# Attention input stage and stores of a macaron transformer block: earlier layer-norm row work, one square on another engine, stores on another queue

## The chip, the cores and the metric

One Trainium2 chip, all 8 of its cores. Each core runs the same program on its own 2 of the 16 sequences, and the cores never talk to each other. The metric is device time in microseconds (us) of the slowest core, so less is better.

A core has five engines with an in-order instruction stream each: TensorE (PE, matmuls; its weight loads are shown as PEld), VectorE (DVE), ScalarE (ACT), GpSimd (POOL) and SyncE (SP). They meet only at semaphores. DMAs are issued from the streams of SP, ACT and POOL.

## The reference, cut to what matters

```python
x = x + 0.5 * ffn(layernorm(x))      # "f1" in the kernel
x = x + attention(layernorm(x))      # 16 heads of 64, causal, softmax
x = x + 0.5 * ffn(layernorm(x))      # "f3"

layernorm: (x - mean) / sqrt(var + 1e-5)          over the 1024 features
ffn:       h = relu(x W_fc^T)^2; y = h W_proj^T; 5 spiking steps over y,
           mem = 0.9*mem + y - reset; result = mean number of spikes
x: [16, 2048, 1024] float32
```

A core has 2 sequences of 2048 tokens.

## The kernel before

Activations are kept feature-major: a tile is 256 tokens, stored as 8 chunks `dk` of 128 features (partitions) by 256 tokens. A core has 16 such tiles, 8 per sequence. Three phases run one behind the other, with a barrier (`kb.barrier`) over all engines and DMAs between them: `emit_ffn(... "f1")`, `emit_attn()`, `emit_ffn(... "f3")`. Between phases the residual goes through DRAM (`x1t`, `x2t`).

There is no scheduler. `KB.op`, `KB.mm` and `KB.dma` append each operation to its engine's stream in the order of the Python code, and derive the semaphore waits from the buffers that it reads and writes. So the place of a call in the code is its place on its engine. `KB.mm` also puts a drain of TensorE ahead of a matmul now and then (`_maybe_drain`), by how many columns went to how few PSUM banks.

**The layer norm** (`emit_ln_parts`, L339 to L424) comes in seven parts, so that they can be woven into other work:

- `a1_mms`: 8 float32 matmuls of `x` against a column of ones into PSUM bank 6 (sum of x). Names: `pw<-ax,c_onesc`.
- `a2_pre`: the square of the tile, 128x2048, on ACT (L354) or, called with "vector", on DVE (L359).
- `a2_mms`: 8 matmuls of the square against ones into bank 7. Names: `pw<-axsq,c_ones`.
- `b_pre`: five DVE operations on one row of 256 (L370 to L382), then Ln and Exp on ACT (L385, L388; this is the reciprocal root), then one DVE product (L392). Names: `arw` (`f1rw`, `f3rw` in the feed-forward phases).
- `b_mms`: two float32 matmuls that spread the two rows over 128 partitions, into banks 6 and 7; the trace shows them as 4 instructions. Names: `pw<-arw,c_onesf`.
- `b_post`: one DVE copy of both from PSUM (L405).
- `stage_c`: per chunk `dk` a DVE product (L415) and a DVE subtraction (L418), 16 operations in all. Each chunk has a buffer mark of its own, so that matmuls that need chunk 0 can start when chunk 0 is there.

**Attention, input stage** (`emit_attn`, L771 to L883): per sequence the weights are loaded and cast, then a loop `st` over 8 tiles computes q, k and v. `a_ln(0)` makes the first normalised tile ahead of the loop. Inside the loop body, with `stg` the parts of the layer norm of tile `st + 1`, the order is:

1. q: two groups of 32 matmuls (`pw<-alnx,awq`) and 4 ACT evictions each (L840); k the same.
2. `a1_mms`, `a2_pre("vector")`, `a2_mms` of the next tile.
3. v for the first 128 tokens (`scl` = 0): 16 matmuls of 512 columns (`pw<-awv,alnx`), 2 bias matmuls (`pw<-abvb,c_onesr`), and one ACT copy out of banks 4 and 5 (L872, `av<-pw`). Then the same for `scl` = 1, in the same two banks.
4. `b_pre`, `b_mms`, `b_post`, `stage_c` of the next tile, and `a_load(st + 2)` on SP.

There are 7 passes with a next tile per sequence, so 14 on a core.

**Attention, core** (L980 to L1236): a loop `qs` over 4 blocks of 512 queries; inside it 8 head pairs `p`. Scores go on PE (L192 form), exponentials on ACT (`ae<-pw,s_negc,c_f`, L1033 and L1043), the causal mask on DVE (L1058), and the product with v on PE (`pw<-ae,av`). When the 8 pairs are done, the output projection runs on PE (`pw<-awvo,awo`), 8 ACT evictions follow (L1208, `ao<-pw,c_bo`), each with two DVE additions into the residual halves `ax0`, `ax1` (L1216), and both halves are stored to `x2t` by two DMAs of 1 MB each. They are issued from POOL. The next block's score matmuls and exponentials follow right behind in the streams of PE and ACT. Behind the fourth block comes the barrier.

**Feed-forward phases** (`emit_ffn`, L426): `wfc` and `wpr` are loaded from POOL's and ACT's queue. In f3 these loads are 8 DMAs of 1 MB from each queue; the 8 of ACT stand ahead of every other ACT instruction of the phase. Then three tiles of `x` are loaded from SP, and the layer norm of tile 0 runs by itself: `kb_mms(a1m()); a2p(); kb_mms(a2m()); bpre_f(); ...` (L539). For the later tiles its parts are woven into the matmul rounds, with the square on DVE.

`emit_ln` (L332) is defined and called nowhere.

Of the kernel before, what the change touches and what calls it, by code (L numbers as in the profile page):

```python
# [239 lines left out]
def build_nc(S=S_FULL, detect_races=False, debug_outputs=False):  # L240
# [41 lines left out]
    kb = KB()  # L282
# [3 lines left out]
    def mksbuf(stack, name, shape, dt):  # L286
        t = stack.enter_context(nc.sbuf_tensor(name, shape, dt))
        bufs[name] = Buf(name)
        return t

    def B(n):
        return bufs[n]

    with top:
# [33 lines left out]
        def kb_mms(lst):  # L328
            for o, l, rr, nc_, pb, st_, sp, rd in lst:
                kb.mm(o, l, rr, nc_, pb, start=st_, stop=sp, reads=rd)  # L330

        def emit_ln(xt_t, xn, lnx_t, lnxn, xsq_t, xsqn,  # L332
                    ab_t, abn, rows_t, rowsn, tmp_t, tmpn):
            a1m, a2p, a2m, bpre, bmms, bpost, c = emit_ln_parts(
                xt_t, xn, lnx_t, lnxn, xsq_t, xsqn, ab_t, abn,
                rows_t, rowsn, tmp_t, tmpn)
            kb_mms(a1m()); a2p(); kb_mms(a2m()); bpre(); kb_mms(bmms())
            bpost(); c()

        def emit_ln_parts(xt_t, xn, lnx_t, lnxn, xsq_t, xsqn,  # L340
                          ab_t, abn, rows_t, rowsn, tmp_t, tmpn):
# [83 lines left out]
        def emit_ffn(src_dram, dst_dram, first, tag):  # L425
# [8 lines left out]
            if first:  # L434
              with ExitStack() as st2:
                stg = mksbuf(st2, tag + "wst", [128, 2 * F4], F32)
# [43 lines left out]
            else:  # L480
                for j in range(8):
                    kb.dma("gpsimd",
                           wfc.ap().rearrange("p (c n) -> p c n",
                                              c=8)[:, :, j * 512:
# [51 lines left out]
            for j in range(min(3, nt)):  # L536
                load_tile(j)
            a1m, a2p, a2m, bpre_f, bmms_f, bpost_f, c_f = ln_stages(0)
            kb_mms(a1m()); a2p(); kb_mms(a2m()); bpre_f(); kb_mms(bmms_f())  # L539
            bpost_f(); c_f()  # L540
            pending_spike = [None]


# [195 lines left out]
        def emit_attn():  # L739
# [24 lines left out]
            for b in range(BL):  # L764
# [50 lines left out]
                for st in range(nst):  # L815
                    stg = a_ln_parts(st + 1) if st + 1 < nst else None
# [30 lines left out]
                    if stg is not None:  # L847
                        kb_mms(stg[0]())
                        stg[1]("vector")
                        kb_mms(stg[2]())  # L850
                    for scl in range(2):
                        sc = st * 2 + scl
                        for dk in range(8):
                            for hf in range(2):
                                kb.mm(PB[4 + hf][:, 0:512],
                                      lnxv[:, dk * 256 + scl * 128:
                                          dk * 256 + scl * 128 + 128],
                                      wvb[:, dk * 1024 + hf * 512:
                                          dk * 1024 + (hf + 1) * 512],
                                      512, B(f"pb{4 + hf}"),  # L860
                                      start=(dk == 0), stop=False,
                                      reads=(B(f"awv{b}c{dk}"),
                                             bufs.setdefault(
                                                 f"alnx{st % 2}d{dk}",
                                                 Buf(f"alnx{st % 2}"
                                                     f"d{dk}"))))
                        for hf in range(2):
                            kb.mm(PB[4 + hf][:, 0:512], c_onesr[:],
                                  c_bvb[:, hf * 512:(hf + 1) * 512], 512,
                                  B(f"pb{4 + hf}"), start=False, stop=True,  # L870
                                  reads=(B("abvb"), B("c_onesr")))
                        kb.op("scalar", lambda e, sc=sc: e.copy(  # L872
                            v_buf.ap().rearrange(
                                "p (a c) -> p a c", c=65)[
                                :, sc * 16:(sc + 1) * 16, 0:64],
                            PW[2][:, 0:1024].rearrange(
                                "p (a c) -> p a c", c=64)),
                            reads=(B("pb4"), B("pb5")),
                            writes=(B("av"),))
                    if stg is not None:  # L880
                        stg[3]()
                        kb_mms(stg[4]())
                        stg[5]()  # L883
                        stg[6]()
                    if st + 2 < nst:
# [3 lines left out]
                                         c=65)[:, :, 64:65], 1.0),  # L889
# [113 lines left out]
                for qs in range(nqs):  # L1003
# [220 lines left out]
                                      reads=(B(f"ax{half}"), aob),  # L1224
                                      writes=(B(f"ax{half}"),))
                    for half in range(2):
                        kb.dma("gpsimd",
                               d_x2t[b, :, qs * 512 + half * 256:
                                     qs * 512 + (half + 1) * 256].rearrange(
                                   "(c p) n -> p c n", p=128),  # L1230
                               x_in[half].ap().rearrange(
                                   "p (c n) -> p c n", c=8),
                               reads=(B(f"ax{half}"),))
# [20 lines left out]
            for n in [k2 for k2 in bufs if k2.startswith("alnx")]:  # L1254
                del bufs[n]

        emit_ffn(d_xt, d_x1t, first=True, tag="f1")
        emit_attn()
        emit_ffn(d_x2t, d_out, first=False, tag="f3")

        with ExitStack() as semstack:
# [54 lines left out]
```

How the kernel before makes its waits and increments, by code:

```python
            def body(eng):  # L220
                for o in kb.eng[engname].ops:
                    for sem, val in o.waits:
                        eng.wait_ge(sem.h, val)
                    inst = o.fn(eng)
                    for sem, val in o.incs:
                        inst.then_inc(sem.h, val - sem._last)
                        sem._last = val
                for q, pool in kb.dma_sems.items():
                    if q == engname:
                        for dsem in pool:
                            if dsem.n > 0:
                                eng.wait_ge(dsem.h, dsem.n)
```

## Time and profile before

| | us |
|---|---|
| median of 2 runs | 5642.16 (5638.68 to 5645.64) |
| the profiled execution, its own time | 5642.93 |
| its span on the slowest core (core 3) | 5641.1 |
| spans of all cores | 5628.7 to 5641.1 |
| mean granted TensorE clock, core 3 | 0.823 |

| stage on core 3 | from | to | us |
|---|---|---|---|
| f1 with its weight loads | 0 | 1599.0 | 1599.0 |
| attention, first sequence: weights, q/k/v, bound | 1599.0 | 2162.8 | 563.8 |
| attention, first sequence: core | 2162.8 | 2912.8 | 749.9 |
| attention, second sequence, whole | 2912.8 | 4227.5 | 1314.7 |
| f3 with its weight loads | 4227.5 | 5641.1 | 1413.6 |

How to read it: the time that is compared is the execution's own (5642.93 here); the span goes from the first to the last instruction of the core and is 1.8 us shorter. Busy shares say little by themselves, since the stages have different limits, so the rows below are of single stretches. PEclk is the granted TensorE clock as a share of its full 2.4 GHz; 0.50 is 1.2 GHz. In a timeline row the numbers are start, length, engine, line, operation, `out<-in`, shapes and count; in square brackets the idle time of the engine just before, and who ended it. "PEq", "ACTq", "SPq" are the sequencers, which wait, branch and issue DMAs.

### The profile page before, as it was taken

What the parts mean: (1) busy time and instruction counts of PE and PEld (TensorE: products, weight loads), DVE (VectorE), ACT (ScalarE), POOL (GpSimd) and SP (SyncE); (2) the same over time, 40 slices, a digit from 0 to 9 for tenths busy, and PEclk for the clock granted to TensorE, in tenths of its full rate; (3) what the DMA queues carried; (4) which work ended last, traced back from release to release, by engine and by line L of the source; (5) the groups of instructions that cost most, each with busy time, mean ns of one, the idle gap of its engine ahead of it and who ended that gap; (6) DMA issues with size and microseconds to landing.
All of it is one profiled execution on the core that took longest, in us unless ns stands there. A gap on an engine that the chain in (4) does not pass through costs nothing.

```text
span 5641.1 us, 65993 instructions; the slowest of 8 cores (5628.7 to 5641.1 us)
## 1 busy us (share of the span) xinstructions
PE 3818.6 (68%) x24194; PEld 2246.7 (40%) x24194; DVE 2173.2 (39%) x3207; ACT 1995.0 (35%) x2419; POOL 59.4 (1%) x90
## 2 busy tenths in 40 slices
PE   0188888888807763666645773566665888888885
PEld 0066666666603321111112330121213666666664
DVE  0135545545432244322222225322221545554555
ACT  1133333333302212555731221456651333333333
POOL 0000000000000000000000000000000000000000
PEclk9999999999958875677767885666777999999997
DMA  4600000000030001010021001000004000000000
GB/s 166 214 16 31 16 31 31 16 31 31 16 112 23 23 1 45 30 30 30 1 82 53 23 8 45 30 30 1 30 17 140 21 26 31 31 16 31 31 16 23
DMA packets 129017, 222.38 MB, mean 39 GB/s; under 512 B 3760, under 2 KB 102064, under 8 KB 126656
## 3 DMA queue, kind: packets, MB, share of 16 engines
q1 hardware_dynamic: 99840, 100.67, 5.6%
q0 software_dynamic: 17408, 75.56, 3.8%
q10 hardware_dynamic: 11456, 41.95, 2.3%
q8 instruction: 201, 3.29, 0.2%
q14 instruction: 112, 0.92, 0.1%
HBM read 151.05 MB, written 67.11 MB: 39 GB/s over the span
## 4 chain that ended last, share of the span: by engine, by line
PE 39%; DVE 26%; ACT 16%; issue 10%; DMA 8%; DVEq 1%; ACTq 1%; POOL 0%; POOLq 0%; SPq 0%
PE pw L188 37%; ACT ae L1033 5%; ACT f3xbf L698 2%; ACT f1xbf L698 2%; DVE f3m L694 2%; DVE f1m L694 2%; DVE f1m L689 2%; DVE f3m L689 2%; PE pw L192 2%; DMA astg<-wq 2%; DVE s_cden L922 2%; ACT ae L1043 1%; DVE awvu L1135 1%; DMA f1wst<-wfc 1%; DVE ae L1058 1%
## 5 line engine op out<-in xcount | busy, mean ns | idle before, releaser
L188 PE MATMUL pw<-f3lnx,f3wfc 128*128 128x256 bf16 x4096 | 883.8, 284 | 91.6 <-ACT f3h L622 74.4
L188 PE MATMUL pw<-f1lnx,f1wfc 128*128 128x256 bf16 x4096 | 881.0, 283 | 92.0 <-ACT f1h L622 74.3
L188 PE MATMUL pw<-f3h,f3wpr 128*128 128x256 bf16 x4096 | 866.6, 281 | 0.2
L188 PE MATMUL pw<-f1h,f1wpr 128*128 128x256 bf16 x4096 | 864.5, 281 | 0.3
L188 PE MATMUL pw<-ae,av 128*65 128x512 bf16 (+3 forms) x1664 | 458.3, 381 | 521.3 <-DVE ae L1058 206.3
L1033 ACT ACTIVATE ae<-pw,s_negc,c_f 128x1024 bf16<-128x1024 f32 x448 | 527.1, 1202 | 314.4 <-PE pw L192 240.7
L188 PEld LDWEIGHTS pw<-f3lnx,f3wfc 128*128 128x128 bf16 x4096 | 407.0, 101 | 173.4 <-issue 119.8
L188 PEld LDWEIGHTS pw<-f1lnx,f1wfc 128*128 128x128 bf16 x4096 | 406.0, 101 | 173.1 <-issue 120.4
L188 PEld LDWEIGHTS pw<-f3h,f3wpr 128*128 128x128 bf16 x4096 | 409.4, 100 | 133.8 <-issue 72.0
L188 PEld LDWEIGHTS pw<-f1h,f1wpr 128*128 128x128 bf16 x4096 | 409.1, 100 | 133.0 <-issue 70.5
L188 PEld LDWEIGHTS pw<-ae,av 128*65 128x65 bf16 x1664 | 152.3, 128 | 763.7 <-issue 751.5
L1058 DVE TENSOR_TENSOR ae<-ae,c_mask 128x128 bf16<-128x128 bf16 x512 | 114.4, 225 | 733.3 <-ACT ae L1033 574.8
L622 ACT ACTIVATE f3h<-pw 128x512 bf16<-128x512 f32 x256 | 151.9, 593 | 628.4 <-PE pw L188 628.1
L622 ACT ACTIVATE f1h<-pw 128x512 bf16<-128x512 f32 x256 | 151.9, 593 | 624.7 <-PE pw L188 624.4
L192 PE MATMUL pw<-aq,ak 64*128 64x512 bf16 (+3 forms) x1280 | 274.1, 444 | 2.7 <-issue 2.7
L188 PE MATMUL pw<-f1x,c_onesc 128*1 128x256 f32 x256 | 77.6, 390 | 245.0 <-DMA f1x<-xt 244.9
L188 PE MATMUL pw<-alnx,awq 128*128 128x256 bf16 x1024 | 190.3, 334 | 74.7 <-DVE alnx L418 51.1
L698 ACT ACTIVATE f3xbf<-f3m 128x2048 bf16<-128x2048 f32 x64 | 122.1, 1908 | 208.4 <-DVE f3m L694 208.4
L698 ACT ACTIVATE f1xbf<-f1m 128x2048 bf16<-128x2048 f32 x64 | 122.1, 1908 | 207.9 <-DVE f1m L694 207.9
L192 PEld LDWEIGHTS pw<-aq,ak 64*128 64x128 bf16 x1280 | 59.2, 97 | 300.2 <-issue 292.1
L1043 ACT ACTIVATE ae<-pw,s_negc,c_f 128x768 bf16<-128x768 f32 (+2 forms) x192 | 146.7, 776 | 80.5 <-PE pw L192 65.8
L188 PEld LDWEIGHTS pw<-alnx,awq 128*128 128x128 bf16 x1024 | 106.6, 114 | 164.6 <-issue 139.6
(148 smaller groups left out, 4223.5 us busy)
## 6 DMA issues: line engine op xcount, KB each, us to landing
ax<-x1t SPq DMA_DIRECT2D x32, 1024.0 KB, 7.4
f1x<-xt SPq DMA_DIRECT2D x16, 1024.0 KB, 5.5
x1t<-f1x SPq DMA_DIRECT2D x16, 1024.0 KB, 4.4
x2t<-ax POOLq DMA_DIRECT2D x16, 1024.0 KB, 7.4
f3x<-x2t SPq DMA_DIRECT2D x16, 1024.0 KB, 5.3
out<-f3x SPq DMA_DIRECT2D x16, 1024.0 KB, 4.5
f1wst<-wfc POOLq DMA_DIRECT2D x4, 2048.0 KB, 8.7
f1wst<-wfc ACTq DMA_DIRECT2D x4, 2048.0 KB, 8.2
```

The costliest lines, as they stand in the source:

```text
L188: sp=stop: eng.matmul(o, l, r, start=st, stop=sp))
L192: eng.matmul(o, l, r, start=st, stop=sp, tile_position=tp))
L622: e.activation(a, PW[0][:, pair * 512:(pair + 1) * 512], AF.Relu),
L689: xbf=xbf: e.scalar_tensor_tensor(mb[:], mb[:], 0.9, xbf[:], OP.mult, OP.subtract),
L694: yb=yb: e.tensor_tensor(mb[:], mb[:], yb[:], OP.add),
L698: mb=mb: e.activation(xbf[:], mb[:], AF.Sign),
L922: e.tensor_reduce(s_cden[0:1, 4 + pp:5 + pp], PB[pbk][0:1, 0:512], AX, OP.max),
L1033: ep=ept, b=b: e.activation(ep[:, 0:1024], PW[par2][:, 0:1024], AF.Exp, bias=s_negc[:, b:b + 1], scale=c_f32[:, 0:1]),
L1043: ep=ept, b=b: e.activation(ep.rearrange("p (c n) -> p c n", c=2)[:, :, u0:512], PW[par2].rearrange("p (c n) -> p c n", c=2)[:, :, u0:512] ...
L1058: ep=ept: e.tensor_tensor(ep[:, off:off + 128], ep[:, off:off + 128], c_mask[:], OP.mult),
L1135: e.tensor_copy(wvu[hh * 64:(hh + 1) * 64, 0:512], PB[4 + hh][0:64, 0:512]),
```

## The change

Three edits.

1. The layer norm of tile 0 in f1 and in f3 takes its square on DVE instead of ACT (`a2p("vector")`). The same edit in `emit_ln` reaches no instruction, and `a_ln` in attention keeps its square of tile 0 on ACT.
2. In the q/k/v loop `b_pre` (`stg[3]`) is issued ahead of the v matmuls, and `b_mms` (`stg[4]`) between the two halves of v. `b_post` and `stage_c` stay behind both halves in the code; on DVE nothing stands between them and `b_pre`.
3. The `x2t` stores go from POOL's queue to ACT's.

```diff
@@ emit_ffn
             a1m, a2p, a2m, bpre_f, bmms_f, bpost_f, c_f = ln_stages(0)
-            kb_mms(a1m()); a2p(); kb_mms(a2m()); bpre_f(); kb_mms(bmms_f())
-            bpost_f(); c_f()
+            kb_mms(a1m()); a2p("vector"); kb_mms(a2m()); bpre_f()
+            kb_mms(bmms_f()); bpost_f(); c_f()
@@ emit_attn
                         kb_mms(stg[0]())
                         stg[1]("vector")
                         kb_mms(stg[2]())
+                        stg[3]()
                     for scl in range(2):
...
+                        if scl == 0 and stg is not None:
+                            kb_mms(stg[4]())
                     if stg is not None:
-                        stg[3]()
-                        kb_mms(stg[4]())
                         stg[5]()
                         stg[6]()
@@ emit_attn
                     for half in range(2):
-                        kb.dma("gpsimd",
+                        kb.dma("scalar",
                                d_x2t[b, :, qs * 512 + half * 256:
```

On PE, at the v matmuls of every tile that has a next one (`awv` is the v weight, `abvb` the bias, `arw` the two rows of the layer norm, `awq` and `awk` the weights of q and k of the next tile):

```order
 L188 MATMUL pw<-awv,alnx 128x512 x16
 L188 MATMUL pw<-abvb,c_onesr 128x512 x2
+L188 MATMUL pw<-arw,c_onesf 128x256 x2
 L188 MATMUL pw<-awv,alnx 128x512 x16
 L188 MATMUL pw<-abvb,c_onesr 128x512 x2
-L188 MATMUL pw<-arw,c_onesf 128x256 x2
 L188 MATMUL pw<-alnx,awq 128x256 x64
 L188 MATMUL pw<-alnx,awk 128x256 x64
```

The pair of row matmuls has moved from behind the second half of v to between the halves.

On ACT, at the same place (`av` is the copy of v out of PSUM, `arw` the Ln and the Exp of the row; the lines of the new kernel are one higher from here on):

```order
 L840 ACTIVATE aq<-pw,c_bq 128x256 x8
 L840 ACTIVATE ak<-pw,c_bk 128x256 x8
-L872 CAST av<-pw 128x16x64 x2
 L385 ACTIVATE arw<-arw 1x256
 L388 ACTIVATE arw<-arw,c_f 1x256
+L873 CAST av<-pw 128x16x64 x2
```

Ln and Exp now stand ahead of both copies instead of behind them.

On ACT, where one block of 512 queries ends and the next begins, of the changed kernel (`aden` and `arc` are the Ln and Exp of the last pair's denominators, `ao` the evictions of the output projection, `ae` the exponentials of the next block):

```order
L1142 ACTIVATE aden<-aden 1x1024
L1146 ACTIVATE arc<-aden,c_f 1x1024
L1209 ACTIVATE ao<-pw,c_bo 128x512 x8
L138 DMA x2t<-ax 128x8x256 x2
L1034 ACTIVATE ae_0<-pw,s_negc,c_f 128x1024 x5
L1044 ACTIVATE ae_0<-pw,s_negc,c_f 128x2x384
```

and of the kernel before:

```order
L1141 ACTIVATE aden<-aden 1x1024
L1145 ACTIVATE arc<-aden,c_f 1x1024
L1208 ACTIVATE ao<-pw,c_bo 128x512 x8
L1033 ACTIVATE ae_0<-pw,s_negc,c_f 128x1024 x5
L1043 ACTIVATE ae_0<-pw,s_negc,c_f 128x2x384
```

The two stores, which were the only work of POOL there, now stand between the evictions and the next block's exponentials.

## Rows read from the trace of the kernel before

**Rows 1.** Busy time by stretch: from, to, length, busy of each engine, clock, DMA.

```profile
1688.70:2055.53 366.83, 277.94 (x1508) 146.48 (x1508) 90.19 (x182) 81.90 (x157) 0.00 (x0) 0.88 0.06 18
...
3002.22:3366.62 364.40, 274.59 (x1508) 145.03 (x1508) 90.19 (x182) 81.90 (x157) 0.00 (x0) 0.89 0.06 18
```

**Rows 2.** Timeline, one pass from v of a tile to q of the next.

```profile
1858.31 4.18 PE L188 MATMUL pw<-awv,alnx 128*128 128x512 bf16 x16
...
1860.11 0.28 DVE L382 TENSOR_SCALAR arw<-arw 1x256 f32<-1x256 f32 x1
...
1863.12 1.02 ACT L872 CAST av<-pw 128x1024 bf16<-128x1024 f32 x1 [7.15 <-PE pw L188]
...
1864.28 4.17 PE L188 MATMUL pw<-awv,alnx 128*128 128x512 bf16 x16 [1.25 <-ACT av L872]
...
1868.38 0.60 PE L188 MATMUL pw<-abvb,c_onesr 1*128 1x512 bf16 x2
...
1870.04 0.41 ACT L385 ACTIVATE arw<-arw 1x256 f32<-1x256 f32 x1
...
1871.71 1.81 PE L188 MATMUL pw<-arw,c_onesf 1*128 1x256 f32 x4 [2.73 <-DVE arw L392]
...
1875.52 3.79 PE L188 MATMUL pw<-alnx,awq 128*128 128x256 bf16 x16 [2.00 <-DVE alnx L418]
```

**Rows 3.** Timeline of PE, the row matmuls of another pass.

```profile
1730.78 1.10 PE L188 MATMUL pw<-arw,c_onesf 1*128 1x256 f32 x4 [2.73 <-DVE arw L392]
```

**Rows 4.** Busy time by stretch, 2 us in the pass of rows 2.

```profile
1873.00:1875.00 2.00, 0.52 (x2) 0.00 (x0) 1.16 (x3) 0.00 (x0) 0.00 (x0) 0.50 0.00 0
```

**Rows 5.** End of v's first half to end of q: two of 14 passes, their sum.

```profile
1815.52:1843.06 27.54, 19.41 (x86) 9.54 (x86) 10.11 (x19) 4.92 (x9) 0.00 (x0) 0.75 0.12 39
...
3319.75:3344.96 25.21, 16.38 (x86) 8.28 (x86) 7.91 (x18) 4.92 (x9) 0.00 (x0) 0.86 0.00 1
sum 377.82, PE 252.62 PEld 126.38 DVE 137.11 ACT 68.79 POOL 0.00; mean PE 18.04 PEld 9.03 DVE 9.79 ACT 4.91 POOL 0.00
```

**Rows 6.** Timeline, from one block of queries to the next.

```profile
2295.18 1.43 DVE L1216 TENSOR_TENSOR ax<-ax,ao 128x256 f32<-128x256 f32 x4 [0.21 <-ACT ao L1208]
2295.65 2.30 ACT L1033 ACTIVATE ae<-pw,s_negc,c_f 128x1024 bf16<-128x1024 f32 x2
2296.84 1.79 POOL L138 DMA_DIRECT2D x2t<-ax  x2 [140.45 <-DVE ax L1216]
...
2296.99 0.59 PE L188 MATMUL pw<-ae,av 128*65 128x512 bf16 x2 [3.27 <-ACT ae L1033]
```

**Rows 7.** DMA issues by queue: time in ns, min/median/max, first and last start.

```profile
L138 SPq DMA_DIRECT2D x1t<-f1x x16: 359/366/367, 390.0 to 1593.0; - x16
...
L138 ACTq DMA_DIRECT2D f3wpr<-wprb x8: 366/3247/6969, 4227.7 to 4278.1; - x8
```

**Rows 8.** Timeline, the end of attention and its barrier.

```profile
4216.36 1.43 DVE L1216 TENSOR_TENSOR ax<-ax,ao 128x256 f32<-128x256 f32 x4 [0.21 <-ACT ao L1208]
4218.66 1.76 POOL L138 DMA_DIRECT2D x2t<-ax  x2 [240.33 <-DVE ax L1216]
4227.55 13.07 SPq L138 DMA_DIRECT2D f3x<-x2t  x3
4227.69 55.95 ACTq L138 DMA_DIRECT2D f3wpr<-wprb  x8
```

**Rows 9.** Timeline, layer norm of tile 0 in f3.

```profile
4245.53 6.32 PE L188 MATMUL pw<-f3x,c_onesc 128*1 128x256 f32 x16 [31.18 <-DMA f3x<-x2t]
...
4283.74 1.91 ACT L354 ACTIVATE f3xsq<-f3x 128x2048 bf16<-128x2048 f32 x1 [66.81 <-DMA f3wpr<-wprb]
...
4290.03 0.42 ACT L385 ACTIVATE f3rw<-f3rw 1x256 f32<-1x256 f32 x1 [4.38 <-DVE f3rw L382]
```

**Rows 10.** Timeline, layer norm of tile 0 in f1.

```profile
244.88 6.57 PE L188 MATMUL pw<-f1x,c_onesc 128*1 128x256 f32 x16 [244.88 <-DMA f1x<-xt]
```

**Rows 11.** Groups by line: the square on DVE.

```profile
L359 DVE TENSOR_TENSOR f1xsq<-f1x 128x2048 bf16<-128x2048 f32 x15 | 34.3, 2285 | 0.0
```

More of the change, by code:

```diff
@@ L336, in emit_ln @@
                 rows_t, rowsn, tmp_t, tmpn)
-            kb_mms(a1m()); a2p(); kb_mms(a2m()); bpre(); kb_mms(bmms())
-            bpost(); c()
+            kb_mms(a1m()); a2p("vector"); kb_mms(a2m()); bpre()
+            kb_mms(bmms()); bpost(); c()
         def emit_ln_parts(xt_t, xn, lnx_t, lnxn, xsq_t, xsqn,
```

## The prediction, made before the changed kernel ran

> **What bounds the kernel now.** I read the page first, then busy time by stretch, then timelines of single stretches, since the three edits touch only a few places. The feed-forward phases are dense matmul work, and the change touches them only at their first tile. The two q/k/v loops last 366.8 and 364.4 us, PE is busy in three quarters of them at a mean granted clock of 0.88 and 0.89, DVE in a quarter [rows 1]. So PE sets the pace there but is not full, and the reader should ask what it waits for between two tiles.
>
> One pass of the timeline answers that [rows 2]. v's first half starts at 1858.31. After it PE waits 1.25 us for ACT to copy v out of banks 4 and 5, then v's second half runs from 1864.28 to 1868.98. Only then do Ln and Exp of the next tile's row run on ACT (1870.04), behind the second copy in ACT's stream, although the last DVE operation before them ended at 1860.39. PE stands idle for 2.73 us, runs the row matmuls, waits 2.00 us more for the first normalised chunk, and then takes q's first 32 matmuls at the pace at which DVE makes chunks. So a chain of Ln, Exp, one DVE product, the row matmuls, one DVE copy and 16 DVE operations runs behind v, though its inputs were there 8 us before v ended. The granted clock falls with it: 0.50 in the stretch from 1873 [rows 4].
>
> **Edit 2, the row work beside v.** I take the stretch from the end of v's first half to the end of q, once in each of the 14 passes with a next tile; they sum to 377.82 us, a mean of 26.99 [rows 5]. The shortest, 25.21 us at clock 0.86, splits into 1.25 (wait for the copy) + 4.70 (v's second half, 1864.28 to 1868.98) + 2.73 (PE waits for the row) [rows 2] + 1.10 (row matmuls at full clock) [rows 3] + the rest, 25.21 - 9.78 = 15.43 (DVE copy, chunks, q).
>
> After the change Ln can start when the five row operations are done, 1860.4. Ln 0.41, Exp 0.51 and the DVE product 0.41 with their handoffs took 1.67 us in the old place (1870.04 to the row matmuls at 1871.71) [rows 2]; I allow 2.0. The row is ready at 1862.4, before v's first half ends at 1863.0. So the row matmuls go straight behind the first half, and their 1.10 us lie in the 1.25 us in which PE waits for the copy anyway. DVE copies and makes chunks while PE runs v's second half. The stretch becomes 1.10 + 15.43 = 16.53 us: 8.68 us less. v's second half ends 1.25 + 4.70 = 5.95 us into it; nearly all of q's first 32 matmuls then still have to be issued. At full clock a matmul of 512 columns takes 4.18 / 16 = 0.26 us [rows 2] and one of 256 half of that, so 32 x 0.13 = 4.2 us, and they could end 10.1 us in. DVE's first chunk comes 1.10 + 2.00 = 3.1 us in and each further one about 1.0 us later (four chunks' matmuls took 3.79 us at DVE's pace [rows 2]), the eighth therefore at 10.1 us. DVE and PE are level there, and the 15.43 us hold. 14 x 8.68 = 121.5 us.
>
> The clock comes on top. The 14 stretches hold 377.82 - 14 x 25.21 = 24.9 us more than the shortest would make; the one at 27.54 us ran at 0.75 instead of 0.86 [rows 5]. If PE no longer stops for 2.73 and 2.00 us, part of that is gone; but q's first group still runs in drips, and the clock may drop behind it. I take 15 of 24.9 us. Bounds of edit 2: if the row matmuls don't fit in the copy's wait, 14 x (8.68 - 1.10) = 106 us; with all of the clock, 146 us. I take 121.5 + 15 = 136.5.
>
> **Edit 3, the stores on ACT.** Six of the eight store pairs (blocks 0 to 2 of both sequences) have exponentials behind them. Now the first exponential starts at 2295.65 while DVE's last additions run until 2296.61, and PE waits for that exponential (its next matmul is at 2296.99 after 3.27 us idle); POOL issued the stores beside it [rows 6]. After the change ACT has to wait for the last addition, 0.96 us, and issue the second store, 0.37 us by SP's row for the same shape of transfer [rows 7], plus two handoffs of 0.1: 1.5 us each. Behind the waiting store stand the exponentials, and behind these PE's value products, so it counts in full: 6 x 1.5 = +9.3 us. Bounds: 6 x 0.96 = 5.8, and if both issues were as slow as the slowest on ACT's queue, 6.97 us [rows 7], 6 x 14.9 = 89; I take the SP row, since those slow issues stood in a queue of eight and these are two in an empty one.
>
> The other two pairs stand ahead of a barrier. The last addition ends at 4217.79, POOL's stores begin at 4218.66 and take 0.88 us each to issue, and the barrier opens at about 4227.5 [rows 8]. From ACT the second store would be issued at about 4217.95 instead of 4219.54: 1.6 us earlier, twice, -3.2 us. Bounds 0 and, with a faster landing, -3 each. Here the Trainium skill, "DMA: Bandwidth & Descriptors", section "Issuing engines are not separate DMA queues", says that all queues run on the same 16 DMA engines and that another issuing engine only saves the time to initiate. By that rule the landing stays as it is and the issue is all that is won; no row of before has this store on another queue.
>
> **Edit 1, the first square on DVE.** In f3 the sum matmuls end at 4251.9, but ACT can square only at 4283.74, when the last of its 8 weight DMAs has been issued; Ln follows at 4290.03 [rows 9]. DVE is free from the barrier on and would square in 2.29 us [rows 11] while PE sums. But Ln and Exp still stand behind the same 8 DMAs on ACT. So Ln moves to 4283.74 and no further: -6.3 us, not the 32 us that the wait seems to offer. What is late next is ACT's own queue. In f1 the 16 sum instructions take 6.57 us [rows 10] and cover a square of 2.29 us as they covered ACT's: 0.
>
> **Sum.** Against the profiled execution: 5642.9 - 136.5 + 9.3 - 3.2 - 6.3 = 5506.2, so 5506 us, or 2.4% less; that execution lies 0.8 us above the median of the runs shown, which changes nothing.
>
> **Rivals.**
>
> A, the cover of v is thinner than I think. If the clock sits at 1.2 GHz in v's second half and q's first group, v's half takes up to twice 4.70 us and q's 32 matmuls 8.3 us; q's second group with its evictions takes what is left of the 15.43 us behind the chunks, 15.43 - 2.0 - 8 x 1.0 = 5.4. The stretch would be 1.25 + 9.4 + 8.3 + 5.4 = 24.4 us instead of 16.5. Against 26.99 that leaves 2.6 us per pass, 37 us in all: 5606. For it: the clock does fall to 0.50 in this stretch [rows 4]. Against it: it falls after PE's stop, which goes away.
>
> B, the stores hold ACT. With the slow issues of rows 7 the price is 89 instead of 9.3 us: 5586.
>
> C, slower than before, by the clock alone. Denser but broken matmul work could keep the granted clock at its lower level over the q/k/v loops. Between two stretches of rows 5, 0.11 of clock costs 2.33 us in 26, that is 21.2 us per unit of clock. Down from 0.88 to 0.50 over both loops (731 us [rows 1]) costs 0.38 x 21.2 x 731/26.2 = 225 us: 5731, slower than before though still within 2%. The gain of the forecast is used up, and the kernel slower, from a mean of 0.88 - 0.38 x 137/225 = 0.65 on. The Trainium skill, "TensorE: Matmul & The Clock Gate", section "A second HAM failure mode: psum-queue depth-cycling", tells of a kernel whose short idle times between groups of matmuls made the clock swing between its two levels. The trace agrees only in that both levels occur in one pass [rows 4].
>
> D, edit 2 does nothing, because Ln or the row matmuls wait for something that I missed: 5642.9 - 0.2 = 5643.
>
> **Chances.** Forecast 0.78, A 0.10, B 0.05, C 0.03, D 0.04. A measurement of this kernel can tell about 2%, that is 5529 and 5755. The forecast's own range is 5485 (146 us from edit 2, 5.8 lost on ACT, landing faster) to 5535 (106 us, 1.5 us more per store pair): of its 0.78 about 0.02 lies above 5529. So faster 0.76, within 2% 0.23 (A, B, D, 0.02 of the forecast and 0.02 of C), slower by over 2% 0.01 (the rest of C, with k and v slowed too). The range reaches a little toward A and B: 5480 to 5550.
>
> **What would show it.** In the new profile Ln of a pass stands before the first copy of v, and PE's idle time ahead of the row matmuls (2.73 us now) is near zero; the 14 stretches sum to about 240 us (377.8 - 136.5); the q/k/v loops last about 298 us each. PE waits about 4.8 us instead of 3.27 for the first value product of a block. In f3 Ln follows at once behind the last weight DMA of ACT. I am wrong if a stretch is over 20 us with the row early (A), if a store on ACT takes over 1 us to issue (B), if the loops' clock is under 0.8 (C), or if PE still idles ahead of the row matmuls (D).

## The result, and the profile after

The changed kernel takes 0.9788 of the time before, 95% interval 0.9757 to 0.9819: 2.1% less. It is clearly faster; whether by a full 2% the interval leaves open. Its executions, without those of the next paragraph, took 5519.88 to 5552.20 us, all but one of them under 5527; the profiled one took 5522.82 us. Forecast were 5506 us, with a range of 5480 to 5550.

Some executions, of nearly every kernel here, show the cores of one die or of both at a lower granted clock and take some per cent longer; times and ratios leave those out where a kernel has others, and where a kernel's profile is such a one (edit 1 alone, edit 3 alone), the numbers below are those of its other die, cores 4 to 7.

The page's head, its first part and its clock row (share by 40 slices, in tenths), of the changed kernel:

```profile
span 5521.3 us, 65970 instructions; the slowest of 8 cores (5503.9 to 5521.3 us)
...
PE 3782.3 (69%) x24194; PEld 2246.4 (41%) x24194; DVE 2177.6 (39%) x3209; ACT 1990.1 (36%) x2417; POOL 45.2 (1%) x74
...
PEclk9999999999968975667767975667778999999998
```

The shares hardly tell anything: an edit that touches 14 passes out of a whole program is to be read by stage. The same two loops as in [rows 1], by the same view:

```profile
1689.96:1990.58 300.62, 254.06 (x1508) 144.80 (x1508) 90.20 (x182) 82.37 (x157) 0.00 (x0) 0.95 0.07 22
...
2946.06:3246.85 300.79, 254.50 (x1508) 144.54 (x1508) 90.20 (x182) 82.36 (x157) 0.00 (x0) 0.94 0.07 22
```

The lengths fell from 366.83 and 364.40 to 300.62 and 300.79 us with the same instruction counts; the clock rose from 0.88 and 0.89 to 0.95 and 0.94. PE's busy time fell too, 277.94 to 254.06 us, for the same 1508 matmuls, fewer of them at the lower clock. What is left idle is 46.6 us instead of 88.9.

One pass, the one that answers to [rows 2], in the timeline:

```profile
1836.04 0.28 DVE L382 TENSOR_SCALAR arw<-arw 1x256 f32<-1x256 f32 x1
1836.41 0.41 ACT L385 ACTIVATE arw<-arw 1x256 f32<-1x256 f32 x1 [4.89 <-DVE arw L382]
...
1837.53 0.41 DVE L392 TENSOR_TENSOR arw<-arw 1x256 f32<-1x256 f32 x1 [1.21 <-ACT arw L388]
1837.99 0.60 PE L188 MATMUL pw<-abvb,c_onesr 1*128 1x512 bf16 x2
1838.43 1.02 PE L188 MATMUL pw<-arw,c_onesf 1*128 1x256 f32 x4
1838.68 1.01 ACT L873 CAST av<-pw 128x1024 bf16<-128x1024 f32 x1 [1.25 <-PE pw L188]
1839.56 0.69 DVE L405 COPY aab<-pw 128x512 f32<-128x512 f32 x1 [1.62 <-PE pw L188]
1839.84 3.89 PE L188 MATMUL pw<-awv,alnx 128*128 128x512 bf16 x16 [0.39 <-ACT av L873]
...
1844.47 2.87 PE L188 MATMUL pw<-alnx,awq 128*128 128x256 bf16 x24
...
1847.80 0.60 PE L188 MATMUL pw<-alnx,awq 128*128 128x256 bf16 x4 [0.46 <-DVE alnx L418]
...
1851.55 4.69 PE L188 MATMUL pw<-alnx,awq 128*128 128x256 bf16 x29 [0.20 <-ACT aq L840]
```

Ln starts 0.1 us behind the last row operation of DVE (the bracket names L382 as what ended ACT's idle time); before, it waited for v. The row matmuls follow v's bias matmuls with no bracket at all, so PE did not wait; v's second half waits 0.39 us for the copy instead of 1.25. DVE copies at 1839.56 and makes its chunks beside v, so that q begins with 24 matmuls in a row and meets DVE's pace only in the last eight. But the last row still lasts 4.69 us for 29 matmuls, 0.16 us each; the 24 above took 0.12 each. The clock shows why: 2 us of q's first group, and 2 us of q's second group.

```profile
1846.00:1848.00 2.00, 1.54 (x14) 1.03 (x12) 1.58 (x5) 0.00 (x0) 0.00 (x0) 1.00 0.00 0
...
1852.00:1854.00 2.00, 2.00 (x11) 1.40 (x10) 0.00 (x0) 0.00 (x0) 0.00 (x0) 0.50 0.42 141
```

Before, the clock fell twice in this pass. The fall that [rows 4] showed, behind the waits for the row and for the first chunk, is gone. A second one stood in q's second group already, behind four short waits for q's evictions (`<-ACT aq L840`), which no row shown so far has. Of the kernel before:

```profile
1885.63 4.96 PE L188 MATMUL pw<-alnx,awq 128*128 128x256 bf16 x29 [0.30 <-ACT aq L840]
```

```profile
1887.00:1889.00 2.00, 2.00 (x12) 1.34 (x11) 0.00 (x0) 0.00 (x0) 0.00 (x0) 0.50 0.01 3
```

This second fall is what stayed. Before, these 29 matmuls took 4.72 to 4.99 us in 10 of the 14 passes and 3.33, at full clock, in the other four; now they take 4.38 to 4.99 in 13 and 3.33 in one. On the other cores they were slow in 4 to 9 passes before and are in 13 or 14 now. The stretches of [rows 5], two of 14 and their sum:

```profile
1838.59:1856.23 17.64, 14.94 (x86) 8.54 (x85) 9.69 (x18) 4.10 (x7) 0.00 (x0) 0.90 0.18 59
...
2979.43:2996.07 16.64, 14.76 (x86) 8.52 (x85) 9.70 (x18) 4.10 (x7) 0.00 (x0) 0.90 0.20 64
...
sum 246.43, PE 208.60 PEld 119.58 DVE 131.35 ACT 57.26 POOL 0.00; mean PE 14.90 PEld 8.54 DVE 9.38 ACT 4.09 POOL 0.00
```

At a block boundary, which answers to [rows 6]:

```profile
2232.79 1.43 DVE L1217 TENSOR_TENSOR ax<-ax,ao 128x256 f32<-128x256 f32 x4 [0.21 <-ACT ao L1209]
2233.96 1.01 ACTq L138 DMA_DIRECT2D x2t<-ax  x2
2235.13 2.30 ACT L1034 ACTIVATE ae<-pw,s_negc,c_f 128x1024 bf16<-128x1024 f32 x2 [1.77 <-DVE ax L1217]
...
2236.48 1.04 PE L188 MATMUL pw<-ae,av 128*65 128x512 bf16 x2 [5.15 <-ACT ae L1034]
```

Read it by distances from DVE's last four additions: the first exponential starts 2.34 us after they begin, 0.47 before; PE is idle for 5.15 us, 3.27 before. At the last block and the head of f3, which answer to [rows 8, 9]:

```profile
4107.10 1.43 DVE L1217 TENSOR_TENSOR ax<-ax,ao 128x256 f32<-128x256 f32 x4 [0.21 <-ACT ao L1209]
4108.27 1.00 ACTq L138 DMA_DIRECT2D x2t<-ax  x2
4116.48 8.15 SPq L138 DMA_DIRECT2D f3x<-x2t  x3
4116.78 58.95 ACTq L138 DMA_DIRECT2D f3wpr<-wprb  x8
...
4132.13 2.29 DVE L359 TENSOR_TENSOR f3xsq<-f3x 128x2048 bf16<-128x2048 f32 x1 [23.61 <-DMA f3x<-x2t]
...
4175.83 0.41 ACT L385 ACTIVATE f3rw<-f3rw 1x256 f32<-1x256 f32 x1 [68.17 <-DMA f3wpr<-wprb]
```

From the last additions to the barrier's end it is 9.4 us instead of 11.2. In f3 DVE squares while PE sums, and Ln still starts 43.7 us after the square does, 0.1 us behind the last of ACT's eight weight loads.

The whole, as medians over the cores of each stage's length (f3 head: from the barrier to the first weight matmul). Single edits are in it already, for the sections below:

| us | before | after | edit 2 alone | edit 3 alone | edit 1 alone | stores on SP | other banks | all three |
|---|---|---|---|---|---|---|---|---|
| first q/k/v loop | 364.7 | 299.5 | 298.8 | 365.4 | 362.8 | 299.2 | 244.5 | 243.7 |
| second q/k/v loop | 362.5 | 301.8 | 298.1 | 362.8 | 363.4 | 300.1 | 246.2 | 246.0 |
| first attention core | 737.8 | 745.1 | 738.4 | 742.5 | 739.6 | 739.2 | 745.4 | 737.9 |
| second attention core | 737.9 | 745.2 | 739.6 | 745.5 | 737.5 | 737.5 | 744.5 | 737.1 |
| end of a sequence's last block to barrier, both | 25.7 | 22.3 | 25.7 | 22.6 | 26.1 | 23.3 | 22.5 | 23.2 |
| f3 head | 68.1 | 62.4 | 66.6 | 71.5 | 65.8 | 62.3 | 60.5 | 22.1 |
| f3 matmuls | 1343.0 | 1339.7 | 1342.3 | 1339.7 | 1341.0 | 1340.9 | 1340.5 | 1343.2 |
| span | 5636.0 | 5513.5 | 5507.6 | 5645.9 | 5636.8 | 5500.5 | 5401.7 | 5351.6 |

### The profile page after: what moved, and what is told of

Read it like the earlier page. It is cut to its first block, busy times and chain, and to the rows that moved or that the text cites. A ratio compares the mean times of both kernels' runs of the same rounds, so it can differ in the third digit from the quotient of the medians.

```text
span 5521.3 us, 65970 instructions; the slowest of 8 cores (5503.9 to 5521.3 us)
## 1 busy us (share of the span) xinstructions
PE 3782.3 (69%) x24194; PEld 2246.4 (41%) x24194; DVE 2177.6 (39%) x3209; ACT 1990.1 (36%) x2417; POOL 45.2 (1%) x74
## 4 chain that ended last, share of the span: by engine, by line
PE 39%; DVE 26%; ACT 15%; issue 10%; DMA 8%; DVEq 1%; ACTq 0%; POOL 0%; POOLq 0%; SPq 0%
PE pw L188 37%; ACT ae L1034 5%; ACT f1xbf L698 2%; ACT f3xbf L698 2%; DVE f3m L694 2%; DVE f1m L694 2%; DVE f1m L689 2%; DVE f3m L689 2%; PE pw L192 2%; DMA astg<-wq 2%; DVE s_cden L923 2%; ACT ae L1044 1%; DVE awvu L1136 1%; DMA f1wst<-wfc 1%; DVE ae L1059 1%
## 5 line engine op out<-in xcount | busy, mean ns | idle before, releaser
L188 PE MATMUL pw<-alnx,awq 128*128 128x256 bf16 x1024 | 155.8, 303 | 39.4 <-ACT aq L840 19.6
L626 ACT ACTIVATE f1h<-f1h 128x512 bf16<-128x512 bf16 x256 | 161.2, 630 | 24.1 <-ACT f1h L622 0.8
```

The lines of the kernel that those rows point to most:

```text
L188: sp=stop: eng.matmul(o, l, r, start=st, stop=sp))
L626: kb.op("scalar", lambda e, a=dst: e.activation(a, a, AF.Square), reads=(hB[pair],), writes=(hB[pair],))
```

## The experiments

The theory is that of the prediction: three terms that don't touch each other, nearly all of the gain in edit 2, a small loss from edit 3.

### Each edit alone

**Edit 2 alone**, shown against the changed kernel: edits 1 and 3 taken back.

```diff
-            kb_mms(a1m()); a2p("vector"); kb_mms(a2m()); bpre_f()
+            kb_mms(a1m()); a2p(); kb_mms(a2m()); bpre_f(); kb_mms(bmms_f())
...
-                        kb.dma("scalar",
+                        kb.dma("gpsimd",
                               d_x2t[b, :, qs * 512 + half * 256:
```

> The row work alone is moved beside v (edit 2), squares and stores as before. Theory: all of the gain is here. The two q/k/v loops together lose 126 us (medians of cores 364.7 and 362.5 us before, 299.5 and 301.8 after all three edits), the attention core stays at 738 us per sequence, the time falls to about 5517 us (ratio 0.978). Rival (the stores' queue has a part in the gain, by freeing something in the loops): under 110 us, over 5530 us.

Measured were 5517.63 and 5522.65 us; the median span is 128.4 us under that of before. The loops last 298.8 and 298.1 us, the cores 738.4 and 739.6, the f3 head 66.6. All of the gain, and a little more, is in this one edit.

**Half of edit 2**, against the kernel before: `b_pre` early, the row matmuls behind both halves of v as before.

```diff
                         kb_mms(stg[2]())
+                        stg[3]()
...
                     if stg is not None:
-                        stg[3]()
                         kb_mms(stg[4]())
```

> Of edit 2 only the Ln and Exp part: the row operations are issued ahead of v, but the row matmuls stay behind v's second half, so nothing of the chunk chain lies beside v. Theory (two separate parts: the wait for the row of 2.73 us, and 5.95 us of v beside the chain): the wait ahead of the row matmuls goes to near 0, the stretch from the end of v's first half to the end of q falls from 27.0 to about 24 us, 14 x 2.73 = 38 us, up to 50 with the clock; about 5597 us (ratio 0.992). Rival (it is the Ln wait and the clock drop behind it that cost, the overlap gives little): over 90 us gained, under 5555 us.

The profiled execution took 5607.77 us, and its median span is 42 us shorter than that of before. The ratio to before is 0.9957 with an interval of 0.9901 to 1.0012, where 0.992 had been expected; it contains 1. Its three shortest executions took 5603.72 to 5607.77 us, where 5597 had been expected. The whole time doesn't settle the matter, and what follows rests on the stages of the trace. The loops, and one pass:

```profile
1691.04:2035.28 344.24, 273.73 (x1508) 145.72 (x1508) 90.20 (x182) 82.27 (x157) 0.00 (x0) 0.90 0.06 19
...
2987.88:3326.59 338.71, 268.74 (x1508) 142.91 (x1508) 90.17 (x182) 82.28 (x157) 0.00 (x0) 0.92 0.06 19
```

```profile
1863.48 1.02 PE L188 MATMUL pw<-arw,c_onesf 1*128 1x256 f32 x4
...
1866.50 3.85 PE L188 MATMUL pw<-alnx,awq 128*128 128x256 bf16 x16 [2.00 <-DVE alnx L418]
```

The wait of 2.73 us ahead of the row matmuls is gone (no bracket), the wait of 2.00 us for DVE's first chunk stands as before, and q starts at DVE's pace. So an early row alone is worth 3.5 us in a pass (49.6 us over the 14 stretches, at the upper end of the 38 to 50 expected); the other 5.8 us come from the place of the row matmuls, which lets DVE work beside v's second half. The rival, that the early row alone brings nearly all, is out: it asked for over 90 us.

**Edit 3 alone**, against the kernel before.

```diff
-                        kb.dma("gpsimd",
+                        kb.dma("scalar",
                               d_x2t[b, :, qs * 512 + half * 256:
```

> The stores alone on ACT (edit 3), all else as before. Theory (ACT waits for the last additions and issues two DMAs ahead of the next block's first exponential, 1.9 us, and what comes behind runs longer by the clock): each attention core is 7 us longer (738 to 745 us, median of cores), each barrier behind it 1.5 to 1.9 us sooner, q/k/v loops unchanged: +11 us net, about 5653 us. Rival (the 7 us come from edit 2 by way of the clock or the DMA traffic): core stays at 738 us, and the time is 3 us less than before.

Of cores 4 to 7:

```profile
die 1 (median of its cores): 5645.9 us, clock 0.823
```

That is 9.9 us over the median span of before. The attention cores are 4.7 and 7.65 us longer, where 7 each had been expected, the two barriers together 3.1 shorter, and the f3 head, whose scatter is shown below, 3.4 longer. Sign and place are as expected: the move of the stores costs more time in the cores than it saves ahead of the barriers.

**Edit 1 alone**, against the kernel before.

```diff
-            kb_mms(a1m()); a2p(); kb_mms(a2m()); bpre_f(); kb_mms(bmms_f())
-            bpost_f(); c_f()
+            kb_mms(a1m()); a2p("vector"); kb_mms(a2m()); bpre_f()
+            kb_mms(bmms_f()); bpost_f(); c_f()
```

> The squares of tile 0 of f1 and f3 alone on DVE (edit 1). Theory (Ln still stands behind ACT's 8 weight DMAs): the stretch from the barrier to f3's first weight matmul falls from 68.1 to about 62 us (median of cores), f1's head by 0 to 1 us, nothing else: about 5636 us. Rival (the square frees the whole wait): f3's head falls to under 45 us.

```profile
die 1 (median of its cores): 5636.8 us, clock 0.823
```

The span did not move (5636.0 before), and the f3 head is 2.3 us shorter, not 6.3. Taken apart, median over cores: Ln starts 0.10 us behind ACT's last weight issue, as expected, where it started 6.39 behind it before. But that last issue ended 60.0 us after the barrier instead of 56.0. It ends anywhere from 54.5 to 60.0 us in the kernels run here, with and without edit 1, and nothing in edit 1 stands ahead of these issues on ACT. The f3 head is 66.6 to 71.5 us in the four kernels without edit 1 and 60.5 to 65.8 in the five with it. So the 6.29 us are there in the order of work of every one of these traces, and a single comparison of totals can lose most of them in the scatter of DMA issues.

### Who pays for the stores

**The stores from SP**, all else as in the changed kernel.

```diff
-                        kb.dma("scalar",
+                        kb.dma("sync",
                                d_x2t[b, :, qs * 512 + half * 256:
```

> The changed kernel with its stores on SP instead of ACT. Theory (the loss of 7.3 us per attention core is ACT's: its wait for the additions and the two issues ahead of the exponentials): the core falls from 745 back to 738 us or a little less, the barrier stretch stays at about 11.2 us, since SP issues as fast as ACT: 14 us less than the changed kernel, about 5509 us (ratio to before 0.976). Rival (the loss comes from the transfers themselves, which run beside the next block's start on any fast queue): the core stays at 745 us.

5505.87 to 5511.58 us, ratio to before 0.9758 [0.9716, 0.98]. The block boundary:

```profile
2231.89 1.43 DVE L1217 TENSOR_TENSOR ax<-ax,ao 128x256 f32<-128x256 f32 x4 [0.22 <-ACT ao L1209]
2232.35 2.29 ACT L1034 ACTIVATE ae<-pw,s_negc,c_f 128x1024 bf16<-128x1024 f32 x2
2233.06 0.99 SPq L138 DMA_DIRECT2D x2t<-ax  x2
2233.69 0.59 PE L188 MATMUL pw<-ae,av 128*65 128x512 bf16 x2 [3.26 <-ACT ae L1034]
```

The exponential starts 0.46 us after the additions begin, and PE waits 3.26 us: both as in [rows 6]. The attention cores are back at 739.2 and 737.5 us, and the median span is 13 us under that of the changed kernel, as expected; the two ratios to before overlap, so this too is read by stage. The barrier keeps most of its gain (11.65 us against 12.6 to 13.1 from POOL and 11.2 from ACT). So it is ACT's stream that pays, and in this kernel SP, whose stream is idle there, has the gain without the loss.

**Each store cut in two**, so that ACT issues four DMAs of 0.5 MB per block instead of two of 1 MB, against the changed kernel.

```diff
+                        for h4 in range(2):
+                            kb.dma("scalar",
...
+                                       "(c p) n -> p c n", p=128)[
+                                       :, 4 * h4:4 * h4 + 4, :],
```

> The changed kernel with each store on ACT cut in two, so that ACT issues four DMAs of 512 KB per block instead of two of 1 MB. Theory (of the 2.4 us that each block pays, about 0.5 us is each issue, the rest the wait for the last additions, 0.96 us, and a slower first stretch behind it): the two further issues cost 2 x 0.45 to 0.5 us per block less what lies ahead of the last addition, so 1.5 to 3 us per attention core: 745.1 becomes 747 to 748 us. Rival (the price is the wait for the additions and the clock behind it alone, issues are hidden): the core stays within 0.7 us of 745.1.

```profile
2233.24 1.43 DVE L1217 TENSOR_TENSOR ax<-ax,ao 128x256 f32<-128x256 f32 x4 [0.21 <-ACT ao L1209]
2234.42 3.39 ACTq L138 DMA_DIRECT2D x2t<-ax  x4
2237.96 2.30 ACT L1034 ACTIVATE ae<-pw,s_negc,c_f 128x1024 bf16<-128x1024 f32 x2 [4.15 <-issue]
2239.31 1.03 PE L188 MATMUL pw<-ae,av 128*65 128x512 bf16 x2 [7.53 <-ACT ae L1034]
```

There is one execution of it, 5549.52 us, with q/k/v loops as long as in the changed kernel. The attention cores became 6.8 and 10.1 us longer than with two issues, where 1.5 to 3 had been expected. The sequencer's row tells most of the reason: 3.39 us for four issues where two took 1.01, so 2.4 us more in each of three blocks, 7.1 in all. The 3 us beyond that in the second core stay open. One by one the four issues take 0.37, about 0.5, 0.95 and 1.26 to 1.38 us. The theory held in kind (the issues count on ACT, which the rival denied) and failed in size: each further issue of a row is dearer than the one before, even at half the bytes.

### What still holds q

In the changed kernel PE waits four times for ACT at the border of q's two groups, and the clock falls behind that. It waits as often between q and k and between k's two groups, without such a fall in the pass shown above. Both groups use banks 0 to 3. **Other banks**: the first group of q and of k goes to banks 6, 7, 4, 5, the second to 0 to 3.

```diff
+                                    pq = (6, 7, 4, 5)[hj] if grp == 0 else hj
-                                    kb.mm(PB[hj][:, 0:256],
+                                    kb.mm(PB[pq][:, 0:256],
...
-                                      reads=(B(f"pb{hj}"), B(bias_n)),
+                                      reads=(B(f"pb{pq}"), B(bias_n)),
```

> The changed kernel, with q's and k's first groups of matmuls in PSUM banks 6, 7, 4, 5 and the second ones in 0 to 3, so that no group waits for the four evictions of the one before. Theory (between two groups PE waits about 1.4 us for ACT, three times a tile; and these stops, with q's first group in drips, are what makes the clock fall to 0.50 in q's second group in every pass): 3 x 1.4 x 16 = 67 us less, and 15 us more from the clock in the stretches; q/k/v loops of 300 us fall to 260 us each, about 5445 us (ratio 0.964). Rival (the clock falls behind q's first group in drips whatever the evictions do): 67 us less but a clock of 0.50 still seen in every pass, loops of 267 us. Second rival (a bank freed late, 4 and 5 by the copy of v, sets a new wait): loops over 280 us.

5409.42 and 5409.86 us, ratio to before 0.9586 [0.9544, 0.9627]. Expected were loops of 260 us; they last 244.5 and 246.2:

```profile
1688.65:1935.38 246.73, 229.90 (x1500) 142.85 (x1508) 90.18 (x182) 82.36 (x157) 0.00 (x0) 0.97 0.09 27
...
2889.96:3137.13 247.17, 229.78 (x1500) 142.96 (x1508) 90.18 (x182) 82.37 (x157) 0.00 (x0) 0.97 0.09 27
```

```profile
1754.00 0.39 PE L188 MATMUL pw<-alnx,awq 128*128 128x256 bf16 x2
1755.38 7.11 PE L188 MATMUL pw<-alnx,awq 128*128 128x256 bf16 x62 [0.98 <-ACT av L875]
1762.32 7.15 PE L188 MATMUL pw<-alnx,awk 128*128 128x256 bf16 x64
1769.40 3.62 PE L188 MATMUL pw<-ax,c_onesc 128*1 128x256 f32 x16
```

q and k now are three rows: 2 and 62 matmuls of q and 64 of k, with one stop. q's 64 matmuls took 11.8 us in the changed kernel and k's 10.44; here they take 8.5 and 7.15. A wait of 0.98 us for the copy of v is new (v and q's first group share banks 4 and 5) and costs less than the twelve that it replaces, 3.8 us in a pass. With the stops the fall in q's second group is gone: its last 29 matmuls take 3.33 us at full clock in all 14 passes, on every core. The clock still falls elsewhere, three times in each loop behind its start on the core of the rows above, so the mean is 0.97 and not 1.

The gain of 55 us in a loop was expected to be 40, and the clock is not what was underrated. By the means of 0.95 and 0.97 (0.948 and 0.969 before rounding) the clock takes 15.6 us from the one loop and 7.6 from the other: 8 us a loop, as expected. PE is idle for 46.6 and 16.8 us: 30 us. The other 16 us are PE's busy time at an unchanged clock: a matmul behind a stop is shown with 0.27 us, one in a row with 3.33 / 29 = 0.115. So a stop costs more than the idle time in its bracket.

The Trainium skill, "TensorE: Matmul & The Clock Gate", section "A second HAM failure mode: psum-queue depth-cycling", tells of a kernel at 512 columns whose PE is idle briefly between groups of matmuls that cycle through PSUM banks, and whose clock swings between its two levels. The traces agree at 256 columns, for q's second group: a fall in 13 of 14 passes with the short stops, in none without them.

### What still holds f3

**The other weight loads of f3 from POOL too**, so that nothing stands ahead of ACT's Ln.

```diff
-                    kb.dma("scalar",
+                    kb.dma("gpsimd",
                            wpr[:, j * F4:(j + 1) * F4].rearrange(
```

> The changed kernel, with f3's 8 projection weight loads issued from POOL, between its 8 others, instead of from ACT. Theory (Ln of tile 0 in f3 waits only for ACT's own issues of those loads): Ln follows the row operations at once, about 27 us after the barrier, the stretch from the barrier to f3's first weight matmul falls from 62 to 35 us or so, and the whole by 25 us, to about 5498 us. Rival (the weights themselves are late by then, and the first tile waits for them): the head falls but f3 behind it grows from 1340 us by as much.

The one execution took 5592.79 us at a mean clock of 0.80, and says nothing of the whole, nor of the rival: f1, which the edit doesn't touch, lasts 1368.7 us in it against 1341.8. The head can be read: 21.5 us from the barrier to the first weight matmul instead of 62.4, where 35 had been expected. Ln starts 16.3 us after the barrier, 38 us ahead of the last weight load's issue. Of the 13.5 us beyond the expectation, by medians over the cores, 5.7 come from the x tile, which was not foreseen: the sum matmuls start 6.8 us after the barrier, 13.2 in the changed kernel, and the row operations are done after 16.2 us instead of 21.9. The rest was too large in the expectation: it put the end of the row operations at 27 us, and 8 us between Ln and the first weight matmul, which are 5.7 in the changed kernel and 5.2 here.

**All three**: stores on SP, other banks, f3 loads on POOL.

```diff
-                    kb.dma("scalar",
+                    kb.dma("gpsimd",
                            wpr[:, j * F4:(j + 1) * F4].rearrange(
...
-                                    kb.mm(PB[hj][:, 0:256],
+                                    kb.mm(PB[pq][:, 0:256],
...
-                        kb.dma("scalar",
+                        kb.dma("sync",
                               d_x2t[b, :, qs * 512 + half * 256:
```

> The three together: stores on SP, alternating banks, f3's projection weights from POOL. Theory (three separate places): the sum of the three, 14 + 80 + 25 us less than the changed kernel, about 5405 us (ratio 0.957). Rival (gains overlap, by the clock): under 90 us less, over 5430 us.

> The same kernel as all3, once more, for a ratio with an interval: of its first call only one execution had both dies at an undisturbed clock (5361.8 us). Theory (14 + 110 + 39 us less than the changed kernel, by the stages of the three runs that each had one of the edits): 5360 us, ratio to before 0.950. Rival (that one execution was a lucky one): over 5380 us.

The shortest execution of the first took 5361.76 us, that of the second 5360.66. The ratio to before is 0.9531 [0.9503, 0.9559]: faster, and by over 2%. Expected had been 5360 us and 0.950 for the second, which its shortest execution and the interval's lower end just reach. The expectation of the first, 5405 us, was too high, since the loops gained 110 us and the f3 head 40, not 80 and 25. That gains overlap, its rival, is out.

The head of f3 in the second:

```profile
3992.77 4.79 SPq L138 DMA_DIRECT2D f3x<-x2t  x3
4001.12 2.29 DVE L359 TENSOR_TENSOR f3xsq<-f3x 128x2048 bf16<-128x2048 f32 x1 [16.67 <-DMA f3x<-x2t]
4010.92 0.42 ACT L385 ACTIVATE f3rw<-f3rw 1x256 f32<-1x256 f32 x1 [27.69 <-DVE f3rw L382]
4015.70 0.58 PE L188 MATMUL pw<-f3lnx,f3wfc 128*128 128x256 bf16 x2 [2.01 <-DVE f3lnx L418]
```

What ended ACT's wait ahead of Ln is now DVE's row operation and no DMA; that is the same bracket that named `f3wpr<-wprb` in the changed kernel. The rival, that later weights would hold f3's matmuls instead, is out: they last 1343.2 us, 3.5 more than in the changed kernel and not 25 or more. The 162 us that the median span lies under that of the changed kernel are, by stages, about 112 in the loops, 15 in the cores and 40 in the head, with 3.5 lost behind it and 1 at the barriers. It beats both kernels, by 4.7% and by 2.6% (0.9531 / 0.9788 = 0.974, a quotient of two ratios to before, not a comparison of its own).

## Why the prediction came out as it did

The time was forecast 5506.2 and is 5522.8 for the profiled execution: 16.6 us more, inside the range and on the forecast's own side of all rivals. The two ends of the forecast's own range don't add up as written (by their terms they are 5490 and 5546, not 5485 and 5535), which changes nothing: 5522.8 lies between either pair. By stages the forecast had -136.5 + 9.3 - 3.2 - 6.3 = -136.7; the medians over the cores give -125.9 + 14.5 - 3.4 - 5.8 = -120.6, and the spans -122.5.

- **Edit 2, the mechanism: right.** PE's idle time ahead of the row matmuls is gone in all 14 passes, they lie in the wait for the copy, and DVE works beside v. In the pass shown v's half ends 5.95 us into the stretch, as worked out, and the matmuls of DVE's eighth chunk start 10.3 us in, where 10.1 stood. Edit 2 alone and its half show it.
- **Edit 2, the size: the term of the clock was too large.** The step that failed is "I take 15 of 24.9 us". The stretches sum to 246.43 us, 131.4 less; 121.5 of them are the counted part, which leaves 9.9 for the clock. The reason given there, that q's first group runs in drips, was not the one. The 24.9 us can be taken apart by the last 29 matmuls of q's second group. What they took beyond 3.33 us is 15.5 us over the 14 passes before, and 17.3 after: edit 2 didn't win this part, and the fall even comes oftener, for a reason that no run shows. The other 9.4 us were the part that it could win, and it won them: without the 17.3 the stretches sum to 229.2 us, 2.2 under the 231.4 that were counted. The other-banks kernel shows that the stops for evictions bring this fall about: without them it is gone. They don't always do so: four passes before had the same stops and no fall. The forecast sought the cause on DVE's side only, though the trace of before showed the evictions.
- **Edit 3 in the cores: right in kind, too small.** Taken was 1.5 us in each of six blocks (9.2 us by its terms, written 9.3), and measured are 14.5 / 6 = 2.4. The first exponential is delayed by 1.87 us: 0.96 for the additions, as taken, and 0.91 for the issue and its handoffs, where 0.37 + 0.2 stood. The second store issues in 0.49 to 0.55 us, not in the 0.37 of a lone one [rows 7]. The other 0.5 us is the start of the next block: the first value products run at a granted clock of 0.50 behind the longer stop (1.04 us for two), and ran at full clock before (0.59). The clock fell before as well, but only 1.6 us after PE had begun again. That the longer stop is what brought the fall forward is argued from the rows; no run took it by itself.
- **The barriers: right**, -3.4 against -3.2 us. The Trainium skill, "DMA: Bandwidth & Descriptors", section "Issuing engines are not separate DMA queues", says that another issuing engine only saves the time to initiate. The trace agrees: 1.47 and 1.91 us are won, and the second issue ends 1.2 and 1.9 us sooner behind the last addition. The forecast took 1.6 for both from the row of one. What that sentence doesn't price is the engine's stream that issues: +14.5 us here from ACT, about 1 us from SP.
- **Edit 1: right**, -5.8 against -6.3 us in the f3 head, and in f1's head 1.3 us (257.0 against 258.3), which is within what it differs between kernels. "What is late next is ACT's own queue" is what the loads from POOL showed: 41 us stood behind it.

Of the rivals: A needed a stretch of over 20 us, and it is 17.6. B needed issues of over 1 us on ACT; they took 0.37 and 0.5 (with four per block the last takes about 1.3, so the slow issues of [rows 7] were nearer than they seemed). C needed a loop clock under 0.8; it is 0.94 to 0.95. D needed PE idle ahead of the row matmuls; it is not.

## What to carry to other kernels

When an engine waits for a chain whose inputs were there long ago, move the chain's head and its tail: the head alone was worth 42 us here, both together 128. A DMA on a stream that computes cost its wait and its issue in full here, as often as work stood behind it; the same DMA on an idle stream cost next to nothing, so ask of every issue what is queued behind it. And when PE is slower than its full clock in one place, look at the waits just ahead of that place, even those of 0.3 us, and not only at the longest of the pass: before you price what the clock gives back, find in which rows it is lost.

## What the runs showed of the hardware that was not expected

- Four waits of 0.2 to 0.4 us for evictions went with a clock of 0.50 in the next group in 13 or 14 of 14 passes of the changed kernel and in 4 to 10 before, by core. Without these and the waits at the other borders each loop is 55 us shorter: 30 us of idle time, 8 us of clock, and the rest is what a matmul behind a stop is shown to take beyond one in a row.
- DMA issues from ACT get slower in a row: 0.37, 0.5, 0.95 and about 1.3 us for four of 0.5 MB. With the eight of 1 MB in [rows 7] it is up to 6.97 us. The second of a row took much the same at 0.5 MB (0.47 to 0.53 us) as at 1 MB (0.49 to 0.55). Whether the bytes or the number of transfers in flight set this was not tried.
- The first tile of f3 landed so that its sum matmuls started 6.8 to 7.7 us after the barrier with no weight loads on ACT's queue, and 10.8 to 22.3 us after it with eight issued there beside it (medians over the cores, nine kernels).
- The end of ACT's eight weight issues scatters by 5.5 us between kernels in which nothing else stands ahead of them on ACT, so that a gain of 6 us in the f3 head can only be read from the distances inside it.
